# A gated recurrence computed by blocks of 128 tokens, with a state of keys by values for all that precedes

## The reference, cut to the layer that the change touches

4 batches of 512 tokens, width 256, 4 heads of 64 values, everything in float32.

## Time and profile before

| | |
|---|---|
| time, median of 3 (lowest to highest) | 3184.83 us (3179.32 to 3195.58) |
| the profiled execution: time, span | 3185.87 us, 3184.1 us |
| TensorE matmul busy over the span | 2691.9 us (85%) |
| VectorE busy | 1834.0 us (58%) |
| ScalarE busy | 1185.1 us (37%) |
| GpSimd busy | 434.7 us (14%) |
| granted TensorE clock, mean | 0.918 of full speed |

### The profile page before, as it was taken

One profiled execution on the slowest core, in us unless ns is written; L12 is line 12 of the kernel. 1 busy time (PEld: TensorE's weight loads), 2 busy tenths in 40 slices (PEclk: granted clock), 3 DMA queues, 4 the chain that ended last, 5 costly groups with the idle time before them and its releaser, 6 DMA issues. The chain is left out here.

```text
span 3184.1 us, 35842 instructions
## 1 busy us (share of the span) xinstructions
PE 2691.9 (85%) x12944; PEld 1444.1 (45%) x12944; DVE 1834.0 (58%) x4272; ACT 1185.1 (37%) x2274; POOL 434.7 (14%) x420
## 2 busy tenths in 40 slices
PE   6889952757788699799999879999979999988996
PEld 2333331323445445455554545554545554455554
DVE  5667750135856474367767257658346676626664
ACT  1434420213232153255544145535225553415552
POOL 1004445430000041000023000004100002300000
PEclk8989965877888799899999989999989999999998
DMA  7411044852200200200010100010020001010000
GB/s 224 118 28 29 14 147 126 284 181 95 93 13 1 100 1 1 80 1 1 1 54 7 67 15 1 1 54 1 7 81 1 1 1 53 7 67 1 1 1 7
DMA packets 64837, 156.43 MB, mean 49 GB/s; under 512 B 20838, under 2 KB 40934, under 8 KB 58634
## 3 DMA queue, kind: packets, MB, share of 16 engines
q1 hardware_dynamic: 56346, 143.14, 13.3%
q0 software_dynamic: 7168, 8.50, 1.0%
q10 hardware_dynamic: 1136, 2.37, 0.2%
HBM read 119.81 MB, written 29.74 MB: 47 GB/s over the span
## 5 line engine op out<-in xcount | busy, mean ns | idle before, releaser
L556 ACT ACTIVATE pbuf<-ps,least 128x512 f32<-128x512 f32 (+1 forms) x512 | 456.8, 903 | 308.5 <-DVE least L496 218.1
L565 ACT ACTIVATE work<-ps 128x512 f32<-128x512 f32 x640 | 353.1, 602 | 486.0 <-PE ps L448 486.0
L448 PEld LDWEIGHTS ps<-consts,pbuf 128*128 128x128 f32 x3072 | 341.9, 142 | 264.0 <-issue 237.8
L448 PE MATMUL ps<-consts,pbuf 128*128 128x128 f32 x3072 | 423.2, 280 | 43.1 <-DVE work L520 27.1
L432 PE MATMUL ps<-kH,qT 64*128 64x512 f32 x1536 | 393.9, 632 | 47.2 <-ACT pbuf L556 41.6
L498 DVE CUSTOM_DVE_ANT_0 ps<-ps,mask 128x1024 f32<-128x1024 f32 x256 | 309.0, 1249 | 213.1 <-PE ps L432 212.7
L585 POOL TENSOR_SCALAR pbuf<-pbuf,recip 128x512 f32<-128x512 f32 x128 | 200.0, 1574 | 1574.2 <-DVE recip L506 1574.2
L461 PE MATMUL ps<-work,vh 128*64 128x512 f32 x1536 | 354.6, 605 | 6.0 <-issue 5.3
L512 DVE TENSOR_SCALAR pbuf<-pbuf,recip 128x1024 f32<-128x1024 f32 (+1 forms) x384 | 249.3, 663 | 11.3
L432 PEld LDWEIGHTS ps<-kH,qT 64*128 64x128 f32 x1536 | 135.0, 189 | 198.7 <-issue 128.9
L461 PEld LDWEIGHTS ps<-work,vh 128*64 128x64 f32 x1536 | 105.7, 138 | 238.3 <-issue 238.3
(11 more groups left out here) (309 smaller groups left out, 3360.6 us busy)
## 6 DMA issues: line engine op xcount, KB each, us to landing
early<-in_L_wgu SPq DMA_DIRECT2D x24, 768.0 KB, 7.2
expert_rows<-zero_rows SPq DMA_DIRECT2D x16, 1024.0 KB, 11.4
yg<-expert_rows SPq DMA_DIRECT2D x16, 1024.0 KB, 4.9
early<-in_L_wd SPq DMA_DIRECT2D x24, 384.0 KB, 8.5
arena<-in_L_wo SPq DMA_DIRECT2D x8, 1024.0 KB, 10.4
arena<-in_L_wff SPq DMA_DIRECT2D x4, 2048.0 KB, 9.4
more<-in_L_wgu SPq DMA_DIRECT2D x8, 768.0 KB, 7.7
xb<-x_scratch SPq DMA_DIRECT2D x8, 512.0 KB, 5.3
```

What stands on the lines that cost most here:

```text
L448: last = nc.tensor.transpose(ps[:, 4 + j, c * P:(c + 1) * P], probs[n % np_][:, kc * P:(kc + 1) * P], ident)
L556: nc.scalar.activation(probs[n % np_], scores(n), ACT.Exp, bias=least[:, n % 8:n % 8 + 1], scale=-1.0, accum_out=sums[:, n % 8:n % 8 + 1]) ...
L565: nc.scalar.activation(turned_to(p, half, j), turned_from(j), ACT.Copy).then_inc(kept[half], 1)
```

```diff
...
     PAIR, ROUNDS = 2, 2
-    LAG, PERIOD = 25, 120
-    PRODUCT, KEEP_HEAD = 1, 3
-    SUMS = ((-9, -6, -3, -0.5), (8.5, 13, 17, 20.5), (62, 70, 86, 98), (90, 104, 112, 122))
-    TURN, GATES, STEP = 8.3, 11, 1.8
-    MLSTM, NORM, MIX = 27, 57.5, 77
+    LAG, PERIOD = 25, 106
+    CHUNKS = NT - 1
+    SUMS = ((-9, -6, -3, -0.5), (8.5, 13, 17, 20.5), (50, 57, 75, 84), (92, 98, 104, 112))
+    TURN, GATES, STEP = 8.3, 11, 2.6
+    MLSTM, NORM, MIX = 27, 43.5, 63
     HIDDEN, OUT = 4, 22
...
-        gTs, ens = both("gT1", [P, NT, 36]), both("en1", [P, NT, H1])
+        small_T, ens = both("gT1", [P, NT * 40 + 18]), both("en1", [P, NT, H1])
+        gTs = [g[:, 0:NT * 40].rearrange("p (t k) -> p t k", t=NT) for g in small_T]
+        ends = [g[:, NT * 40:NT * 40 + 12].rearrange("p (h j) -> p j h", h=H1) for g in small_T]
+        ends_half = [g[:, NT * 40 + 12:NT * 40 + 18].rearrange("p (i j) -> p i j", i=2) for g in small_T]
+        ews = both("ew1", [P, 28])
+        w_k = [e[:, 0:12].rearrange("p (j h) -> p j h", j=CHUNKS) for e in ews]
+        e_q = [e[:, 12:24].rearrange("p (j h) -> p j h", j=CHUNKS) for e in ews]
+        decay = [e[:, 24:28].rearrange("p (i j) -> p i j", i=2) for e in ews]
+        vws = [e[:, 2:4, :].rearrange("p a b -> p (a b)")[:, 0:CHUNKS * H1 * 65].rearrange("p (j h d) -> p j h d", j=CHUNKS, h=H1)
+               for e in eTs]
+        states = [w[:, 2 * S:2 * S + 6 * 65].rearrange("p (i j d) -> p i j d", i=2, j=CHUNKS) for w in works]
+        pasts = [w[:, 3 * S:3 * S + CHUNKS * 65].rearrange("p (t d) -> p t d", t=CHUNKS) for w in works]
...
-                    for n in range(H1 * NT):
-                        yield MLSTM + STEP * (n + 0.3)
-                        pool.wait_ge(Ls[u]["d_ready"], since("d_ready", n + 1))
-                        d = eTs[u][:, n % 4, n % NT * P:(n % NT + 1) * P]
-                        nc.gpsimd.affine_select(out=d, in_=d, pattern=[[1, P]], compare_op=ALU.is_ge, fill=0.0, base=0,
+                    for h in range(H1):
+                        yield MLSTM + STEP * h + 2.2
+                        pool.wait_ge(Ls[u]["d_ready"], since("d_ready", h + 1))
+                        d = eTs[u][:, h % 2, :].rearrange("p (t s) -> p t s", t=NT)
+                        nc.gpsimd.affine_select(out=d, in_=d, pattern=[[0, NT], [1, P]], compare_op=ALU.is_ge, fill=0.0, base=0,
                                                 channel_multiplier=-1).then_inc(Ls[u]["dmask_ready"], 1)
 
                 side_by_side(*chains(part))
...
@@ -1894,41 +1911,65 @@
                     yield GATES + 14.5
                     pe.wait_ge(L["stack_ready"], since("stack_ready", 1))
                     for t in range(NT):
-                        last = nc.tensor.transpose(bank[3][:, t * 36:(t + 1) * 36], stacks[u][:, t * P:(t + 1) * P], ident[0:36, 0:36])
+                        nc.tensor.transpose(bank[3][:, t * 40:t * 40 + 36], stacks[u][:, t * P:(t + 1) * P], ident[0:36, 0:36])
+                        nc.tensor.transpose(bank[3][:, t * 40 + 36:t * 40 + 40], G_r[:, t * P:(t + 1) * P], ident[0:H1, 0:H1])
+                    chunk_ends = G_r.rearrange("h (j s) -> h j s", j=NT)[:, 0:CHUNKS, P - 1]
+                    for h in range(H1):
+                        at, half = NT * 40 + 12 + h // 2 * CHUNKS, slice(64 * (h % 2), 64 * (h % 2) + 64)
+                        nc.tensor.matmul(bank[3][:, NT * 40 + h * CHUNKS:NT * 40 + (h + 1) * CHUNKS], minus1[:, h, :], chunk_ends,
+                                         start=True, stop=True)
+                        last = nc.tensor.matmul(bank[3][half, at:at + CHUNKS], minus1[:, h, 0:64], chunk_ends, start=True, stop=True)
                     last.then_inc(L["stackT_ready"], 1)
                     yield MLSTM
                     pe.wait_ge(L["gT_ready"], since("gT_ready", 1))
 
+                    def scores(h):
+                        if h:
+                            pe.wait_ge(L["d_ready"], since("d_ready", h))
+                        nc.tensor.matmul(bank[3], minus1[:, h, :], G_r, start=True, stop=True).then_inc(L["gb_ready"], 1)
+                        if h >= 2:
+                            pe.wait_ge(L["c_ready"], since("c_ready", h - 1))
+                        for t in range(NT):
+                            tile = slice(t * P, (t + 1) * P)
+                            last = nc.tensor.matmul(bank[h % 2][:, tile], ctxT[:, h // 2, tile], qH[:, h, tile], start=True, stop=True)
+                        last.then_inc(L["qk_ready"], 1)
+
+                    def chunk_products():
+                        pe.wait_ge(ctx_in[b], 64)
+                        pe.wait_ge(L["vw_ready"], since("vw_ready", 1))
+                        for j in range(CHUNKS):
+                            for h in range(H1):
...
+                                last = nc.tensor.matmul(bank[2][64 * (h % 2):64 * (h % 2) + 64, at:at + 65], vaug[:, j, h, 0:DH1],
+                                                        vws[u][:, j, h, :], start=True, stop=True)
+                        last.then_inc(L["m_ready"], 1)
+
                     def product(h):
-                        pe.wait_ge(L["c_ready"], since("c_ready", NT * (h + 1)))
+                        pe.wait_ge(L["c_ready"], since("c_ready", h + 1))
                         if h:
                             pe.wait_ge(L["h_kept"], since("h_kept", h))
                         else:
-                            pe.wait_ge(ctx_in[b], 64)
-                        for st in range(NT):
-                            for tc in range(st + 1):
-                                last = nc.tensor.matmul(bank[2][:, st * 65:(st + 1) * 65], cT[:, h % 2, tc, st * P:(st + 1) * P],
-                                                        vaug[:, tc, h, 0:65], start=tc == 0, stop=tc == st)
+                            pe.wait_ge(L["s_ready"], since("s_ready", 1))
+                        for t in range(NT):
+                            tile = slice(t * P, (t + 1) * P)
+                            last = nc.tensor.matmul(bank[2][:, t * 65:(t + 1) * 65], cT[:, h % 2, tile], vaug[:, t, h, 0:65],
+                                                    start=True, stop=True)
+                            if t:
+                                at = (NT + t - 1) * 65
+                                last = nc.tensor.matmul(bank[2][:, at:at + 65], qH[:, h, tile], states[u][:, h // 2, t - 1, :],
+                                                        start=True, stop=True)
                         last.then_inc(L["h_ready"], 1)
 
-                    for h in range(H1):
-                        yield MLSTM + STEP * NT * h
-                        if h:
-                            pe.wait_ge(L["d_ready"], since("d_ready", NT * h))
-                        nc.tensor.matmul(bank[3], minus1[:, h, :], G_r, start=True, stop=True).then_inc(L["gb_ready"], 1)
-                        for tc in range(NT):
-                            n = h * NT + tc
-                            yield MLSTM + STEP * (n + 0.1)
-                            if n >= 2:
-                                pe.wait_ge(L["c_ready"], since("c_ready", n - 1))
-                            nc.tensor.matmul(bank[n % 2][:, tc * P:S], ctxT[:, h // 2, tc * P:(tc + 1) * P], qH[:, h, tc * P:S],
-                                             start=True, stop=True).then_inc(L["qk_ready"], 1)
-                            if h and tc == PRODUCT:
-                                yield MLSTM + STEP * (n + 0.15)
-                                product(h - 1)
-                    yield MLSTM + STEP * (H1 * NT + 0.2)
+                    scores(0)
+                    yield MLSTM + 2.2
+                    chunk_products()
+                    for h in range(1, H1):
+                        yield MLSTM + STEP * h
+                        scores(h)
+                        yield MLSTM + STEP * h + 2.2
+                        product(h - 1)
+                    yield MLSTM + STEP * H1 + 2.2
                     product(H1 - 1)
...
+                    act.wait_ge(L["arg_ready"], since("arg_ready", 1))
+                    nc.scalar.activation(ews[u][:, :], ews[u][:, :], ACT.Exp).then_inc(L["e_ready"], 1)
...
-                    for n in range(H1 * NT):
-                        h, tc = divmod(n, NT)
-                        yield MLSTM + STEP * (n + 0.2)
+                    def weights_of(h):
                         act.wait_ge(L["gb_ready"], since("gb_ready", h + 1))
-                        if n >= 4:
-                            act.wait_ge(L["c_ready"], since("c_ready", n - 3))
-                        nc.scalar.activation(eT[:, n % 4, tc * P:S], bank[3][:, tc * P:S], ACT.Exp, bias=gT[:, tc, h:h + 1])\
-                            .then_inc(L["d_ready"], 1)
-                        if h and tc == KEEP_HEAD:
-                            yield MLSTM + STEP * (n + 0.7)
-                            keep_head(h - 1)
-                    yield MLSTM + STEP * (H1 * NT + 0.6)
```

(92 more changed lines are left out.)

## The result

The changed kernel is slower: 3209.65 us median of 20 runs (3194.03 to 3219.64) against 3187.37 us (3173.38 to 3203.16), ratio 1.0067, 95% interval 1.005 to 1.0084. The profiled execution took 3203.55 us.

What follows compares the result with a forecast made beforehand. TensorE was taken as the fullest engine in the third stage: 21 us less work plus 23 us of old waits, less about 16 us of new ones, gives 28 us saved and 3157 us, 8 in 10 between 3138 and 3176.

Steps and rivals of the forecast that it cites:

- That what the stage saves or loses passes to the end one for one: Third stage, about 700 to 1075 us, between barriers: what it saves shortens the whole run by as much.
- The scores, 62 us to about 30: TensorE, third stage: score columns per head fall from 1280 to 512, so 128 narrow instructions take about 30 us, not 62.
- The added matmuls for chunks and turned rows, 24 us: TensorE, third stage: 96 chunk-state instructions and 80 small ones for turned rows add about 24 us at the products' pace.
- The products, 44.6 us to 31: TensorE, third stage: 224 of 320 product instructions remain, about 13 us less than 44.6.
- 21 us less of TensorE work: Net TensorE work, third stage: savings on scores and products less the added instructions, some 21 us.
- The old waits, 23 us, vanish: TensorE waits some 23 us before scores and broadcasts; hand-off rounds per head fall from four to one, removing these waits.
- The new waits, 16 us: TensorE, third stage: the next product waits while one bank holds a head's product; about 16 us of new waits.
- The loop that holds one bank: Per head: product 1.7, additions 0.8, normaliser 0.8, copy 0.9, hand-offs; about 4.5 to 5 us, against 8.9 before.
- ScalarE 10 us less and VectorE level: Third stage: ScalarE's exponents fall from about 34 to 24 us; VectorE loses 20 us of weighting, gains roughly 22.
- The other side that was named: Longer loop (13 us) and preparation chain (6 us a batch) on TensorE's queue, 0.64 clock: 3198 us; over 0.5% slower: 0.06.

## Why the prediction was wrong: the state path cost about 40 us and the saving was about 20

The main cause, shown by taking it away: the state path (weighted values, chunk products, states, second product, addition of the past) costs the kernel about 39 us. With it left out and all else kept the kernel took 3164.69 us, ratio 0.9945 to the kernel before, against 3209.65 us and 1.0067 with it. In the third stage that is 31.6 us, of which 26.7 are TensorE's busy time and not waiting. What the diagonal blocks save is about 17 to 22 us. The turned rows and block ends, which only the state path needs, were still in that run. They keep TensorE busy for 19.1 us in place of 2.4, ahead of each batch's heads; what they cost the kernel no run shows. The forecast of 3157 us with a gain of 28 was wrong in its direction. Point by point:

- **That what the stage saves or loses passes to the end one for one** held: the stage grew by 18.0 us in the two traces (395.6 to 413.6), the medians by 22.
- **The scores, 62 us to about 30,** held: 28.1 us.
- **The added matmuls for chunks and turned rows, 24 us,** held in sum and not in its parts: 5.0 us for the 96 chunk products (13 by the forecast's pace) and 16.7 for the added transposes and block ends (19.1 less the 2.4 before; 11 by the forecast's pace). Where the latter stand was not priced: ahead of the first batch's heads TensorE spends 5.0 us on turned rows and block ends in place of 0.6, and of the stage's 18.0 us more, 12.6 lie ahead of the heads of the two pairs (5.0 and 7.6).
- **The products, 44.6 us to 31,** is the first step that failed. They were priced by the instruction at the old pace (0.14 us each), and the 224 left take 45.6 us, 0.20 each. A head's fourteen last 1.8 us at the upper of TensorE's two levels and 3.2 at the lower (at 1.2 GHz, the granted clock being 0.5 of 2.4 GHz). In the second batch's heads the granted clock was 0.55, and over the stage it fell from 0.83 to 0.73. The operations that the change leaves alone were put at no change and grew too, by some 11 us: the broadcasts from 22.8 to 27.0, the transposes of the normed input from 11.2 to 14.6, the router's product from 7.7 to 10.6. So the forecast 21 us less of TensorE work became 2.2 us more (297.7 to 299.9). The Trainium skill (TensorE: Matmul & The Clock Gate, Part 1: The HAM clock gate) has the throttled state as the default and activity as what releases it. The trace agrees only in part: the clock is lower in the kernel whose TensorE waits more (0.73 with 113.6 us idle, 0.83 with 97.9), but in one stretch of 20 us, with the changed work in the old places, TensorE was busy throughout, by the profile, at 0.50. What holds the clock down inside the heads was not isolated. Fourteen matmuls put into the 12.3 us wait for the stacked rows, in the second and the fourth batch, left it at 1.00 right behind that wait in the second batch; an idle wait of 4.8 us followed, and the heads behind it ran at 0.55 for 37.1 us as without them.
- **The old waits, 23 us, vanish** held: 2.8 us remain of 23.2.
- **The new waits, 16 us,** is the other step that failed. The wait for a head's copy, which it was meant for, came out at 14.7 us; the waits ahead of the heads were put at nothing. TensorE waits 24.6 us more for the stacked rows of gates, 9.8 more for a head's copy and 6.5 more for the turned rows, 40.9 in all; its idle time in the stage rose from 97.9 to 113.6 us, where the forecast had 7 us less. The longer wait for the stacked rows comes with the new places of the pieces: the old work in them has 39.8 us of it. The loop that holds one bank (product, addition, normaliser, copy, next product) was put at 4.5 to 5 us a head; it took 6.6 in the second batch. The product was 3.2 us there and not 1.7, and two copies came 1.4 and 0.6 us after their normaliser, as ScalarE was at other work in its fixed order (the normaliser ends at 806.38, the copy starts at 807.82). The loop was also compared with 8.9 us from one head to the next of the old kernel, which contained pieces of the other batch. The fair measure is the pair of batches: 93.0 us before, 93.9 us now. The heads of a batch became 13 to 18 us shorter (51.0 to 37.6 us in the first, 54.9 to 37.0 in the second), but the batches, which had overlapped by 13 us, now stand 19 us apart, with TensorE waiting 12.3 us at one go for the second batch's gates.
- **That this loop costs, and how much:** with the heads' products spread over three of the same four banks, and every operation kept, the kernel took 3185.74 us (ratio 0.9978), 24 us less by the medians and 28 by the ratios; the step from head to head fell to 5.3 us. The Trainium skill (PSUM — Partial Sum Buffer, Summary: rules for kernel authors) advises a different bank where PSUM is read while a matmul runs, with the semaphores kept by bank. This run shows what such a spread is worth in time, 24 to 28 us here. With the second product and the addition alone left out it took 3186.98 us (ratio 0.9992). So the part of the state path in every head costs about 24 us and the preparation, once a batch, about 15 (22 by the medians). The two sums of 24 are not the same time: without the second product and the addition the wait for a head's copy stayed at 14.4 us, and 17.7 of the stage's 21.5 us were TensorE's busy time; with three banks that wait was gone.
- **ScalarE 10 us less and VectorE level** held nearly: in the stage ScalarE is busy 8.8 us less (107.8 to 99.0) and VectorE 5.3 more (245.9 to 251.2).
- **The other side that was named** (a longer loop and the preparation all on TensorE's queue, at the lower clock: 3198 us) is near to what happened, and it was given too small a chance. The longer loop and the lower clock came. TensorE did not wait for the weighted values (no idle time before the chunk products). Its 3198 is the 13 us of the loop added to 3185; the 6 us a batch of the preparation are not in it.

The new places of the pieces are not the cause of the loss, though they move the waits. With the places of before the changed work took 3201.16 us, ratio 1.0055 (1.0027 to 1.0083), not to be told from 1.0067: the wait for the stacked rows fell from 38.9 to 19.1 us and the one for a head's copy rose from 14.7 to 31.5. The old work in the new places was slower by 32 us (ratio 1.0101).

Left open: why the preparation costs 15 us or more when its chunk products keep TensorE busy for 5.0 us (in the stage of the traces it is 10.0 us, 9.1 of it TensorE's busy time); what the block ends ahead of the heads cost; and how much of all this is the clock alone, as no run held the clock level and changed nothing else.

## What to carry to other kernels

When work is made smaller by a split into a local part and a carried state, price the added instructions at the pace that they will have, and the loop that one buffer closes, not the columns. Here the second product (six matmul instructions a head) and two VectorE operations cost about 24 us, most of it TensorE's own time, and letting the heads take three banks in turn gained 24 to 28. Look also at what the small steps ahead of the first product take: 5.0 us here in place of 0.6 ahead of the first heads, though what this cost the kernel was not measured by itself. Where two streams are interleaved in fixed order, compare the time of the pair, as the time from one piece to the next in one stream holds the other stream's work. Take TensorE's pace for the new form from rows at the clock that the new schedule will be granted, as the shorter pieces here ran at 0.55 in one batch's heads.

## What the runs showed of the hardware that was not expected

TensorE can be busy throughout, by the profile, and still be granted half its clock. With the changed work in the old places it was busy 20.00 of 20 us, in 86 matmuls, most of 65 and 128 columns, at 0.50. In the stretch of the feed-forward layer, busy 19.2 of 20 us with 61 matmuls of 256 and 512 columns, the granted clock was 1.00:

```profile
770.85:790.85 20.00, 20.00 (x86) 14.78 (x86) 10.62 (x61) 4.25 (x18) 1.27 (x2) 0.50 0.21 53
```

```profile
870.00:890.00 20.00, 19.22 (x61) 10.28 (x60) 18.58 (x55) 3.44 (x5) 0.00 (x0) 1.00 0.20 79
```

(the second row is of the changed kernel). At the lower level the same instructions take longer, so a high busy share there is no sign of a full pipeline: one head's fourteen product matmuls were 1.8 us at one level and 3.2 us at the other. GpSimd's mask over four blocks in one operation took 634 ns, against 307 ns for one block: four blocks in one call cost about half of four calls.
